# Two wide attentions of a four-layer network: V as the stationary operand in column halves, key sums on GpSimd, one out-projection per batch

### What is the reference?

```python
q = (x @ Wq).reshape(b, s, H, DH)
k = (x @ Wk).reshape(b, s, H, DH)
v = (x @ Wv).reshape(b, s, H, DH)
scores = jnp.einsum('bqhd,bkhd->bhqk', q, k) * SCALE
attn = jax.nn.softmax(scores, axis=-1)
out = jnp.einsum('bhqk,bkhd->bqhd', attn, v).reshape(b, s, H * DH)
return out @ Wo + bo
```

### What was edited?

V is stored as 16 x 64 plain columns, without the ones. The wide attentions get a function of their own. V (128 keys x 64) becomes the stationary operand, and `probs_t` (up to 512 queries) streams; two heads write the two partition halves of one PSUM bank. GpSimd adds the four key blocks of `probs_t` of each head, TensorE multiplies the sums by a block of ones, and VectorE takes the reciprocal of the whole 128x512 result and multiplies the product by it. The out-projection accumulates in PSUM over the eight groups of a batch, and the gate is applied once per batch. The turned maxima move from `o_ps` to a part of `s_ps`.

```diff
@@ -388,28 +388,18 @@
 def values_by_parts(core, name, w, width):
 
     nc = core.nc
-    loaded, vps, va, vd, v_ones, w_high, w_split, h_high, h_split = (signal(core, n) for n in (
-        "loaded", "v_psum", "v_by_act", "v_by_dve", "v_ones", "w1_high", "w1_split", "h_high", "h_split"))
-    v, dv, C = core.v, width // HEADS, 512
+    loaded, vps, va, vd, w_high, w_split, h_high, h_split = (signal(core, n) for n in (
+        "loaded", "v_psum", "v_by_act", "v_by_dve", "w1_high", "w1_split", "h_high", "h_split"))
+    v, C = core.v, 512
     jobs = [(t, c) for t in range(NT) for c in range(width // C)]
     with ExitStack() as ctx:
         tmp = lambda n, dt=F32: ctx.enter_context(nc.sbuf_tensor(f"{n}_{name}", [P, width], dt))
         w_sb, w_hi, w_lo = tmp("wv"), tmp("wv_high", F32R), tmp("wv_low", F32R)
         ps = ctx.enter_context(nc.psum_tensor(f"v_ps_{name}", [P, 4, C], F32))
...
-        heads = C // dv
-        head_columns = lambda t, h, n: v[:, t, h * (dv + 1):(h + n) * (dv + 1)]\
-            .rearrange("p (h e) -> p h e", e=dv + 1)
-        out_of = lambda t, c: head_columns(t, c * heads, heads)[:, :, 0:dv]
-        bank = lambda n: ps[:, n % 4, :].rearrange("p (h c) -> p h c", c=dv)
+        bank = lambda n: ps[:, n % 4, :]
         columns = lambda c: slice(c * C, (c + 1) * C)
         tokens = lambda b: slice(b * S, (b + 1) * S)
...
-            @block.gpsimd
-            def _(pool):
-                ones = v[:, :, 0:HEADS * (dv + 1)].rearrange("p t (h e) -> p t h e", e=dv + 1)[:, :, :, dv]
-                pool.memset(ones, 1.0).then_inc(v_ones.sem, 1)
-                pool.memset(v[:, :, HEADS * (dv + 1):], 0.0).then_inc(v_ones.sem, 1)
...
-                        act.activation(out_of(t, c), bank(n), ACT.Copy).then_inc(va.sem, 1)
+                        act.copy(v[:, t, columns(c)], bank(n)).then_inc(va.sem, 1)
...
-                        dve.tensor_copy(out_of(t, c), bank(n)).then_inc(vd.sem, 1)
-    stage_ends(core, loaded=16, v_psum=len(jobs), v_by_act=len(jobs) // 2, v_by_dve=len(jobs) // 2, v_ones=2,
+                        dve.tensor_copy(v[:, t, columns(c)], bank(n)).then_inc(vd.sem, 1)
...
+def wide_attention(core, layer, causal, wq, wk, wo, bo):
+    nc = core.nc
+    G, DV, SCALE = 8, 64, 64 ** -0.5
+    NG, NJ = B * G, B * HEADS
+    QR = 5
...
+    CLEARS = 4
+    Z_STEPS = Q if causal else Q - 1
...
+        wo_sb, bo_sb, bog = tmp("wo_sb", [P, G, P]), tmp("bo_sb", [P, P]), tmp("bo_gated", [P, P])
+        q_st, q_b = tmp("q_parts", [P, QR, S], F32R), tmp("q_parts_b", [P, QR, S], F32R)
+        k_a, k_b = tmp("k_parts_a", [P, 4, S], F32R), tmp("k_parts_b", [P, 4, S], F32R)
+        pt = tmp("probs_t", [P, 4, Q, S])
+        zs = tmp("key_sums", [P, 2, S])
+        rz = tmp("z_inverse", [P, S])
+        nm = tmp("neg_max", [P, 2, Q])
...
+        ctx_t = tmp("ctx_t", [P, S])
+        yg = rz[:].rearrange("p (q d) -> p q d", q=Q)
+        s_ps, p_ps = psum("s_ps", [P, 2, S]), psum("p_ps", [P, 2, S])
+        qk_ps, o_ps, z_ps, y_ps = (psum(n, [P, S]) for n in ("qk_ps", "o_ps", "z_ps", "ya_ps"))
...
+        keys = lambda i: (i + 1) * P if causal else S
+        seen = lambda i: slice(i * P if causal else 0, S)
+        half = lambda j: slice(j % 2 * 64, j % 2 * 64 + 64)
+        other = lambda j: half(j + 1)
+        max_rows = lambda j: slice(other(j).start, other(j).start + Q)
+        turned = s_ps[0:Q, 1, 0:P]
+        STEPS_OF = ((), (0,), (1,), (2, 3))
...
+                def select(j):
+                    pool.wait_ge(*probs((j + 1) * Q))
+                    pool.tensor_tensor(tick[:], core.zeros[:, 0:1], core.zeros[:, 0:1], ALU.add)
+                    for i in range(Q):
+                        own = pt[:, j % 4, i, i * P:(i + 1) * P]
+                        last = pool.affine_select(out=own, in_=own, compare_op=ALU.is_ge, fill=0.0, base=0,
+                                                  pattern=[[1, P]], channel_multiplier=-1)
+                    last.then_inc(masked.sem, 1)
+                    pool.wait_ge(*masked(j + 1))
+                def sum_keys(j):
+                    a, out = pt[:, j % 4], zs[:, j % 2]
+                    if j >= 2:
+                        pool.wait_ge(*z_full(j // 2))
+                    n = j * (Z_STEPS - 1)
+                    if causal:
+                        pool.tensor_copy(out[:, 0:P], a[:, 0, 0:P]).then_inc(z_step.sem, 1)
+                        n += 1
+                    else:
+                        pool.wait_ge(*probs(j * Q + 2))
+                    pool.tensor_tensor(out[:, seen(1)], a[:, 0, seen(1)], a[:, 1, seen(1)], ALU.add).then_inc(z_step.sem, 1)
+                    for c in range(2, Q):
+                        n += 1
+                        pool.wait_ge(*z_step(n))
+                        if not causal:
+                            pool.wait_ge(*probs(j * Q + c + 1))
+                        last = pool.tensor_tensor(out[:, seen(c)], out[:, seen(c)], a[:, c, seen(c)], ALU.add)\
+                                   .then_inc((z_step if c < Q - 1 else z_summed).sem, 1)
...
+                for j in range(NJ + 1):
+                    if j % 2 == 0 and j // 2 + 2 < NG:
+                        split(j // 2 + 2)
+                    if j >= 1:
+                        if causal:
+                            select(j - 1)
+                        sum_keys(j - 1)
...
+                def scores(j, i):
+                    if i == 0:
+                        pe.wait_ge(*q_made(j + 1))
+                        pe.wait_ge(*k_high(j + 1))
+                    if i == 1 and j:
+                        pe.wait_ge(*max_placed(j))
+                    if j or i >= 2:
+                        pe.wait_ge(*neg_max(j * Q + i - 1))
+                    mm = pe.matmul(s_ps[:, i % 2, 0:keys(i)], q_st[:, j % QR, i * P:(i + 1) * P], k_a[:, j % 4, 0:keys(i)],
+                                   start=True, stop=True)
+                    if causal:
+                        mm = pe.matmul(s_ps[:, i % 2, i * P:(i + 1) * P], core.ident_bf[:], core.mask[:], start=False,
+                                       stop=True, skip_group_check=True)
+                    mm.then_inc(s_full.sem, 1)
+                def turn_max(j):
+                    pe.wait_ge(*neg_max((j + 1) * Q))
+                    pe.matmul(turned, nm[:, j % 2, :], core.ident[:], start=True, stop=True).then_inc(max_turned.sem, 1)
+                def scores_t(j, i):
+                    if j or i >= 2:
+                        pe.wait_ge(*probs(j * Q + i - 1))
+                    into = p_ps[:, i % 2, seen(i)]
+                    pe.matmul(into, k_a[:, j % 4, i * P:(i + 1) * P], q_st[:, j % QR, seen(i)], start=True, stop=False)
+                    if i == 0:
+                        pe.wait_ge(*k_made(j + 1))
+                        pe.wait_ge(*max_placed(j + 1))
+                    pe.matmul(into, k_b[:, j % 4, i * P:(i + 1) * P], q_b[:, j % QR, seen(i)], start=False, stop=True)\
+                      .then_inc(probs_full.sem, 1)
+                def times_v(g, c):
+                    if c == 0:
+                        pe.wait_ge(*ctx_made(g))
+                    pe.wait_ge(*(masked(2 * g + 2) if causal else probs((2 * g + 1) * Q + c + 1)))
+                    for h in range(2):
+                        j = 2 * g + h
+                        f = (in_batch(g) * 2 + h) * DV
+                        mm = pe.matmul(o_ps[half(h), seen(c)], core.v[:, batch(g) * Q + c, f:f + DV], pt[:, j % 4, c, seen(c)],
+                                       start=c == 0, stop=c == Q - 1, skip_group_check=True)
+                    if c == Q - 1:
+                        mm.then_inc(o_full.sem, 1)
+                def totals(g):
+                    pe.wait_ge(*z_summed(2 * g + 2))
+                    pe.wait_ge(*z_inverse(g))
+                    for h in range(2):
+                        mm = pe.matmul(z_ps[half(h), :], core.ones[:, 0:DV], zs[:, h, :], start=True, stop=True)
+                    mm.then_inc(z_full.sem, 1)
+                def project_out(g):
+                    pe.wait_ge(*ctx_made(g + 1))
+                    if in_batch(g) == 0:
+                        pe.wait_ge(*y_gated(batch(g)))
+                    for q in range(Q):
+                        mm = pe.matmul(y_ps[:, q * P:(q + 1) * P], ctx_t[:, q * P:(q + 1) * P], wo_sb[:, in_batch(g), :],
+                                       start=in_batch(g) == 0 and q == 0, stop=in_batch(g) == G - 1,
+                                       skip_group_check=True)
+                    mm.then_inc(y_full.sem, 1)
+                def window(j):
+                    g = (j - 3) // 2
+                    has_v = j >= 3 and g < NG
+                    chunk = 0 if j % 2 else 2
+                    if j < NJ:
+                        scores(j, 0)
+                    if 1 <= j <= NJ:
+                        turn_max(j - 1)
+                    if has_v:
+                        times_v(g, chunk)
```

(251 more changed lines are left out.)

### Where does the old version spend its time?

How to read it: one execution, slowest core, us unless ns; L and a number is a source line. 1 busy time by engine, 2 the same in 40 slices (tenths; PEclk the granted TensorE clock), 3 DMA queues, 4 the chain that set the end, 5 groups by cost and what they waited for, 6 DMA issues and landing times. The chain is left out here.

```text
span 2641.0 us, 43928 instructions
## 1 busy us (share of the span) xinstructions
PE 2212.1 (84%) x12924; PEld 1799.8 (68%) x12924; DVE 1782.9 (68%) x3742; ACT 1272.8 (48%) x2392; POOL 688.4 (26%) x1601
## 2 busy tenths in 40 slices
PE   6699999996899599999689998469859999997052
PEld 5588888885677388888557776248648888886051
DVE  3466666664999477777579996559936777774233
ACT  3455555553788344444345554335535666663030
POOL 0411111101321433333221210024343333330415
PEclk8899999997999699999789998679979999997586
DMA  3000000000220000000021100024200000000072
GB/s 112 24 8 8 8 8 8 8 2 10 97 71 16 8 4 4 4 4 2 11 83 50 45 24 1 6 78 151 92 25 13 10 10 10 10 4 1 31 207 65
DMA packets 81230, 88.17 MB, mean 33 GB/s; under 512 B 16028, under 2 KB 64727, under 8 KB 80983
## 3 DMA queue, kind: packets, MB, share of 16 engines
q1 hardware_dynamic: 77816, 78.79, 9.5%
q0 software_dynamic: 3328, 8.33, 1.0%
HBM read 75.34 MB, written 11.80 MB: 33 GB/s over the span
## 5 line engine op out<-in xcount | busy, mean ns | idle before, releaser
L734 PE MATMUL o_ps<-v,probs_t 128*128 (+1 forms) x4608 | 645.1, 277 | 2.1 <-POOL probs_t L646 1.8
L848 ACT ACTIVATE probs_t<-p_ps 128x512 f32<-128x512 f32 (+3 forms) x768 | 362.1, 489 | 582.3 <-PE p_ps L716 350.8
L734 PEld LDWEIGHTS o_ps<-v,probs_t 128*128 128x128 f32 x4608 | 599.1, 192 | 50.9 <-issue 28.4
L923 DVE TENSOR_REDUCE neg_max<-s_ps 128x1 f32<-128x512 f32 (+3 forms) x768 | 424.0, 553 | 165.6 <-PE s_ps L695 112.6
L692 PE MATMUL s_ps<-k_parts_a,q_parts 128*128 128x512 f32 (+3 forms) x768 | 319.4, 417 | 41.8 <-ACT k_parts_a L842 17.1
L706 PE MATMUL p_ps<-q_parts,k_parts_a 128*128 128x512 f32 (+3 forms) x768 | 301.5, 396 | 0.1
L1475 DVE TENSOR_TENSOR a_low_e<-weighed_e,a_high_e 128x512 fp32r<-128x512 f32 (+1 forms) x324 | 268.9, 830 | 0.3
L644 POOL TENSOR_TENSOR tick<-zeros 128x1 f32<-128x1 f32 x512 | 113.6, 222 | 489.9 <-ACT probs_t L848 486.3
L79 PE MATMUL up_ps<-h_high_e,w_high_e 128*128 128x512 f32 (+1 forms) x520 | 210.2, 404 | 19.7 <-DVE h_low_e L1499 19.1
L1416 ACT CAST a_high_e<-weighed_e 128x512 fp32r<-128x512 f32 (+1 forms) x324 | 199.4, 615 | 51.2 <-DVE weighed_e L1470 49.1
L934 DVE TENSOR_TENSOR q_parts_b<-o_ps,own_tile 4x512 fp32r<-4x512 f32 x128 | 87.1, 680 | 196.8 <-PE o_ps L723 196.8
(11 more groups left out here) (287 smaller groups left out, 4253.2 us busy)
## 6 DMA issues: line engine op xcount, KB each, us to landing
g_slot_e<-g_rows SPq DMA_DIRECT2D x66, 512.0 KB, 3.9
wq_slot<-l_wq SPq DMA_DIRECT2D x80, 64.0 KB, 1.8
slots_in<-zeros SPq DMA_DIRECT2D x8, 512.0 KB, 7.4
wk_slot<-l_wk SPq DMA_DIRECT2D x64, 64.0 KB, 1.9
w_slot_e<-l_w SPq DMA_DIRECT2D x16, 256.0 KB, 2.9
se_xb<-slots_in SPq DMA_DIRECT2D x16, 256.0 KB, 3.3
se_w<-l_w SPq DMA_DIRECT2D x16, 256.0 KB, 3.4
slots_out<-se_y POOLq DMA_DIRECT2D x16, 256.0 KB, 3.4
```

Of the source, the lines that this page charges most:

```text
L734: mm = pe.matmul(o_ps[:, h % 2, i, 0:PV_COLS], pt[:, h % 2, c, i * P:(i + 1) * P], core.v[:, batch(g) * Q + c, bass.ds((in_batch(g) * hpg ...
L848: act.activation(pt[:, h % 2, i, seen_by(i)], p_ps[:, i % 2, seen_by(i)], ACT.Exp)\
L923: dve.tensor_reduce(nm[:, h % 2, q:q + 1], s_ps[:, i % 2, 0:keys(q)], AX_X, ALU.max, negate=True)\
```

### What were the times without the change?

| | |
|---|---|
| time, median of 3 | 2645.41 us |
| profiled execution, its span | 2641.0 us (4.4 us under the median; it is one launch, and no other time is listed for it) |
| TensorE matmul busy | 2212.1 us (84%) |
| TensorE weight load busy | 1799.8 us (68%) |
| VectorE busy | 1782.9 us (68%) |
| ScalarE busy | 1272.8 us (48%) |
| GpSimd busy | 688.4 us (26%) |

### What was expected?

TensorE was taken to bound both wide attentions; net plus 1.0 us a group in layer 0 and 2.2 in layer 3, 32 groups each, about 100 us, less some 5 for shorter clearing, gave 2740 us, range 2655 to 2850.

### Did it help?

Change in run time: +11.9%.

The changed kernel took 2958.94 us (median of 4 runs, 2951.18 to 2962.05) against 2644.1 us for the kernel before in the same comparison: a ratio of 1.1189, 95% interval 1.1168 to 1.1210. The span of the profiled execution grew from 2641.0 to 2956.2 us.

A forecast was written before the change was run, and what follows sets the result against it.

The forecast's parts named there:

- The reciprocal and its chain: Both wide attentions: 512-element reciprocal about 3.6 us, then normalise 0.7 before the next V product; TensorE stands still 3.4 us per group.
- The clock: TensorE after its standstill: no cost forecast; a partly lowered clock was mentioned only for the 0.63 us row, taken as 0.45.
- TensorE's own saving: TensorE in both wide attentions: its own work falls by about 2.4 us a group in layer 0, 1.2 in layer 3.
- The old V products: Removed from TensorE per group: 64 V instructions at 0.132 us, 8.4 us, in layer 0; 40, about 5.2 us, in layer 3.
- the four turns of the context: Removed from TensorE in each group of the wide attentions: the turns of the context, about 0.6 us.
- the streamed V blocks: Added on TensorE per group: 16 instructions of up to 512 columns, halves overlapping; about 5.3 us in layer 0, 3.3 in layer 3.
- the totals: Added on TensorE per group: 4 instructions for the row totals, about 1.3 us in layer 0 and in layer 3.
- The mask of layer 3: GpSimd's mask clearing in layer 3: no wait forecast; the only standstill priced was the reciprocal chain's 3.4 us per group.

### Why the direction was right and the size was not

The kernel became 315 us slower; some 95 had been forecast. The main cause of the measured time: the row totals now need a reciprocal of 128x512 elements, 3.36 us, and TensorE waits out its chain in every group, because the totals, the reciprocal, the normalise and the next V product into the one PSUM bank follow on one another. In layer 3 the clearing of the causal mask on GpSimd ends later still. Behind most of these standstills TensorE runs on at half clock. With the reciprocal replaced by a copy and the causal mask left out, the kernel took 2631.4 us, so these two waits and what they bring are the whole loss.

- **The reciprocal and its chain: right, the wait priced 0.7 us too long.** The forecast took 3.6 us for it from two short reciprocals (170 ns for 4 elements a row, 253 for 16) and a standstill of 3.4 us a group. Measured: 3.36 us, and a wait of 2.7 us before the V product in layer 0. The Trainium skill, "VectorE: DVE Perf Modes", in the note on the eight ALU slices, says that the reciprocal is an iterative division with a repeat count of 8. The trace cannot show the iteration; it shows 3358 ns against 692 for a plain copy of the same 128x512 elements, 4.9 times as long.
- **The clock: left out, and the largest single miss.** This is the step that failed most: the forecast let TensorE stand still 3.4 us a group and priced nothing behind it. Behind a standstill of 2.7 us the granted clock was 0.50 for over 5 us. It was not so behind each: with the same wait 7 groups of layer 0 took 17.9 us at full clock, and 13 took 20.5 us or more at a mean of 0.83 or 0.84. Filling the wait with useless products, in both attentions, took the time from 2958.94 to 2842.44 us: 116 us that the forecast had at zero.
- **TensorE's own saving: oversized.** The forecast had 2.4 us less work a group in layer 0 and 1.2 in layer 3. With the waits gone a group took 1.0 less and 0.3 more: 1.4 and 1.5 us a group, some 90 us over 64 groups. TensorE's busy time did fall, by 1.5 and 0.6 us, but short waits of 0.4 and 0.9 us a group came with it, which the forecast had at nothing. Most of them stand before the projections of the queries and keys, which now share one PSUM bank and wait for VectorE to empty it; that sharing the bank is the reason was read off and not tested. Two prices inside the sum were wrong and nearly cancelled, which was luck. The old V products were taken at busy time over count, 0.132 us each, but they are pipelined: in the timeline of the kernel before, eight of them start at 302.89 and the next operation at 303.75, 0.108 each, so 64 are 6.9 us and not 8.4.

```profile
302.89 1.03 PE L734 MATMUL o_ps<-v,probs_t 128*128 x8
303.75 0.60 PE L745 MATMUL turn_ps<-ident,ctx_sb 128*128 128x128 f32 x4
304.10 0.48 PE L692 MATMUL s_ps<-k_parts_a,q_parts 128*128 128x512 f32 x1
```

  The same rows price the four turns of the context at 0.35 us, where 0.6 had been taken. On the other side the streamed V blocks came out cheaper than forecast, 1.01 us from their start to the next start for both heads (four a group, 4.0 us against 5.3), and the totals 1.1 against 1.3. Put together, 7.2 us removed and 5.1 added make 2.1 us, near the 2.4 of the forecast. Busy time fell by 1.5 only; where the other 0.6 us went was not traced. Two such products one after the other would take an estimated 1.8 us at the full clock: a product of 512 columns and two instructions in the last layer of the kernel before took 0.91. So the two halves do overlap. The Trainium skill, "TensorEngine Tiling (Array Packing)", Tiling Modes, says that tiles operate independently; the 1.01 us agree with that.
- **The mask of layer 3: overlooked.** The forecast had the same standstill in both layers. The mask was applied tile by tile before; now GpSimd clears all four tiles of a head at once, behind the key sums of the other head and the weight split, and TensorE waits 4.1 us. Replacing the reciprocal alone did not move layer 3 (19.1 us a group). Leaving out the mask alone brought 17.7, both together 13.1. Applying the mask before the split gave the same 17.7, and 2910.28 us in all: about 50 us of the loss.

Per group, then, in layer 0: work with its short waits -1.0, reciprocal chain +2.8 (17.8 us a group with the waits filled, 15.0 with a copy for the reciprocal), clock +1.4, together +3.2 us. In layer 3: work with its short waits +0.3, the two chains +4.0 (17.1 us a group with the waits filled, 13.1 with both gone), clock +2.0, together +6.3, against 6.2 between the rounded means. That layer 3 saves less work than layer 0 was only read off, not tested: the totals stream 512 columns even where the causal V blocks have 128.

### What carries over to other kernels?

When a layout turns four row totals per partition into a full row of them, price what is done to the totals, not only the matmuls, and write the chain from producer to the buffer's next use. A TensorE standstill of about 3 us is to be charged twice here, once as wait and, behind most of them, once as half clock, and filling it with useless products shows how much is which. A group taken from the timeline is not the mean of its stage: reckoned from one group of 20.5 us, a stage whose mean was 19.2 promised a gain of 180 us and gave 132. Price pipelined instructions from start to start in the timeline, and where two engines end waits at the same instruction, take away both before you call either harmless. Not run: a second buffer for the product with V, or a copy of it out of PSUM before the reciprocal ends, either of which might let the next V product start without waiting for the reciprocal.

### What did the runs show of the hardware that was not expected?

A standstill of 2.7 us in a group of 20.5 us, in which TensorE was busy for 17.52 us, was followed by a granted clock of 0.50 for over 5 us. The same standstill in other groups of the same stage was followed by full clock (17.86 us a group, 1.00); what decides between them no run shows. Two 128*64 products on the two column halves (four instructions of 512 float32 columns) take 1.01 us at full clock, little more than one alone, 0.91. A reciprocal costs 6.6 ns per element of a row on VectorE (3358 ns for 512), a plain copy 1.4 (692).
